# Attention scores by strips: each 128-key score matmul becomes four 32-key matmuls on column strips of the array

**Trace summary.** The page is one execution under the profiler, slowest core; times in us unless marked ns, Lnnn a source line. Parts: engine busy times, 40 slices in busy tenths (PEclk is TensorE's granted clock), DMA queues, the critical chain, the costliest instruction groups (busy, mean ns, idle before and its releaser), DMA issues.

```text
span 483.2 us, 6914 instructions
## 1 busy us (share of the span) xinstructions
PE 411.9 (85%) x2463; PEld 165.3 (34%) x2468; DVE 217.7 (45%) x440; ACT 307.5 (64%) x320; POOL 106.7 (22%) x101
## 2 busy tenths in 40 slices
PE   8985999999999999999999999999057799979500
PEld 2621222222222212222242232364023489969500
DVE  4482044214412441244157888759989222212163
ACT  2744899999999999999978989834000013312226
POOL 9200030000000000000001110101600577777602
PEclk9857999999999999999999999977659989989955
DMA  4269699424000440005311000000000048720062
GB/s 131 65 177 215 198 332 425 143 54 77 0 0 13 87 100 0 0 0 100 66 35 43 2 0 24 1 20 1 1 0 1 21 117 276 267 82 17 15 178 87
DMA packets 27005, 40.72 MB, mean 84 GB/s; under 512 B 3784, under 2 KB 16528, under 8 KB 26984
## 3 DMA queue, kind: packets, MB, share of 16 engines
q1 hardware_dynamic: 24872, 38.66, 27.9%
q0 software_dynamic: 2048, 1.72, 1.5%
q10 hardware_dynamic: 64, 0.07, 0.1%
HBM read 31.45 MB, written 9.90 MB: 86 GB/s over the span
## 4 chain that ended last, share of the span: by engine, by line
PE 63%; issue 11%; DVE 8%; ACT 7%; DMA 6%; POOL 3%; ACTq 0%; SPq 0%; POOLq 0%; DVEq 0%
PE PS L425 23%; PE PS L446 23%; ACT probs L703 4%; PE PS L606 4%; PE PS L628 2%; DMA xrow<-x_d,gidx 2%; PE PS L478 2%; POOL xrow L1263 1%; DVE xres L1158 1%; POOL routed_d L1269 1%; PE PS L611 1%; PE PS L363 1%; PE PS L629 1%; DMA shift_d<-bound 1%; DMA xT_s<-in_xT 1%
## 5 line engine op out<-in xcount | busy, mean ns | idle before, releaser
L703 ACT ACTIVATE probs<-PS 128x1536 f32<-128x1536 f32 (+1 forms) x176 | 240.5, 1412 | 29.6 <-PE PS L425 27.9
L425 PE MATMUL PS<-qst,kst 96*128 96x512 bf16 x512 | 138.7, 388 | 7.8 <-DMA qst<-shift_d 5.1
L446 PE MATMUL PS<-probs,vst 128*32 128x512 f32 x1024 | 136.7, 606 | 0.1
L425 PEld LDWEIGHTS PS<-qst,kst 96*128 96x128 bf16 x512 | 37.4, 98 | 149.2 <-ACT probs L703 101.8
L904 DVE LOAD_MASK_SELECT den<-PS x16 | 0.2, 14 | 145.1 <-PE PS L446 145.1
L761 ACT ACTIVATE sil<-PS 128x320 f32<-128x320 f32 (+1 forms) x32 | 11.8, 371 | 72.0 <-PE PS L606 69.2
L906 DVE RECIPROCAL den<-den 128x512 f32<-128x512 f32 x16 | 53.6, 3353 | 0.6
L1210 POOL COPY vst<-v_s 128x256 f32<-128x256 f32 x8 | 3.2, 401 | 184.9 <-PE PS L446 143.5
L1263 POOL DMA_INDIRECT xrow<-x_d,gidx x32 | 31.1, 971 | 38.5 <-issue 38.2
L446 PEld LDWEIGHTS PS<-probs,vst 128*32 128x32 f32 x1024 | 20.2, 108 | 55.3 <-issue 53.8
L352 PE MATMUL PS<-zero 128*128 128x512 bf16 x116 | 36.3, 476 | 2.3 <-DVE zero L787 1.5
(11 more groups left out here) (207 smaller groups left out, 378.7 us busy)
## 6 DMA issues: line engine op xcount, KB each, us to landing
ring<-in_wgroups SPq DMA_DIRECT2D x16, 960.0 KB, 7.0
kst<-kparts_d SPq DMA_DIRECT2D x24, 192.0 KB
qst<-qparts_d SPq DMA_DIRECT2D x24, 192.0 KB
kparts_d<-k_parts SPq DMA_DIRECT2D x10, 256.0 KB, 4.6
routed_d<-zero SPq DMA_DIRECT2D x8, 256.0 KB, 3.3
rt<-routed_d SPq DMA_DIRECT2D x8, 256.0 KB, 4.7
qparts_d<-q_parts SPq DMA_DIRECT2D x6, 256.0 KB, 5.5
xT_s<-in_xT SPq DMA_DIRECT2D x2, 512.0 KB, 5.2
```

The costliest lines, as they stand in the source:

```text
L425: mm = pe.matmul(PS[:, 3 * (g % 2) + k % GU, :], kst[u][:, hd, c * P:(c + 1) * P], qst[u][:, hd, ih * QH:(ih + 1) * QH], start=True, stop= ...
L446: mm = pe.matmul(PS[32 * hd:32 * hd + 32, 6 + u, :], vst[u][:, c, hd, :], probs[:, of % ERING, k % GU, :], start=(c == 0), stop=(c == BT - 1),
L703: act.activation(probs[:, g % ERING, 0:n, :], PS[:, 3 * (g % 2):3 * (g % 2) + n, :], ACT.Exp, scale=SCALE).then_inc(s["exp_done"], 1)
```

**Starting point.**

- median of 3 runs: 484.61 us
- span of the profiled execution: 483.2 us
- TensorE matmuls busy: 411.9 us (85%), 2463 instructions
- TensorE weight loads busy: 165.3 us (34%), 2468 instructions
- ScalarE busy: 307.5 us (64%)
- VectorE busy: 217.7 us (45%)
- score matmuls (line 425): 512, 138.7 us busy, from 41.3 to 305.6 us
- weighted sums (line 446): 1024 records, 136.7 us busy
- exps (line 703): 176, 240.5 us busy

**Task.**

```python
q = (x @ Wq + bq).reshape(B, S, H, Dh)          # B, S, H, Dh = 2, 1024, 16, 8
latent = x @ Wl + bl
k = (latent @ Wk + bk).reshape(B, S, H, Dh)
v = (latent @ Wv + bv).reshape(B, S, H, Dh)
scores = jnp.einsum('bihd,bjhd->bhij', q, k) * SCALE
attn = jax.nn.softmax(scores, axis=-1)
out = jnp.einsum('bhij,bjhd->bihd', attn, v).reshape(B, S, D)
out = out @ Wo + bo
...
x = _layernorm(x + _L0_attn_ref(x, ...), axis=-1)
x = _layernorm(x + _L0_ffn_ref(x, ...), axis=-1)
```

**Modification.** Each score matmul had 128 columns of keys and wrote 128 partitions. It is replaced by four matmuls with 32 columns each, which write partitions 0 to 31, 32 to 63, 64 to 95 and 96 to 127 of the same bank. All four read the same queries. Operands, values and semaphores stay the same.

```diff
                 for k in units_of(gl):
                     c, hd = k // HPG, k % HPG
-                    mm = pe.matmul(PS[:, 3 * (g % 2) + k % GU, :], kst[u][:, hd, c * P:(c + 1) * P],
-                                   qst[u][:, hd, ih * QH:(ih + 1) * QH], start=True, stop=True)
+                    for j in range(4):
+                        strip = slice(32 * j, 32 * j + 32)
+                        mm = pe.matmul(PS[strip, 3 * (g % 2) + k % GU, :], kst[u][:, hd, c * P + 32 * j:c * P + 32 * j + 32],
+                                       qst[u][:, hd, ih * QH:(ih + 1) * QH], start=True, stop=True, skip_group_check=True)
                 mm.then_inc(s["scores_ready"], 1)
```

**Predicted.** The prediction saw TensorE and ScalarE almost level, the chain of waits running through TensorE's score and weighing matmuls. Three quarters of 8.7 + 8.2 plus about 2 us of idle time, 14 us, came back, giving 471 us, between 463 and 488.

**After the run.** Change in run time: -3.1%.

The changed kernel takes 468.91 us (median of 5 runs, 468.01 to 473.78), the kernel before 484.78 us in 5 runs beside it: ratio 0.969, 95% interval 0.964 to 0.974. The forecast was 471 us.

A forecast was written before the change was run, and what follows sets the result against it.

The forecast's parts named there:

- Changing the shape costs about 0.1 us: In TensorE's loop, a switch between full array and four 32-column strips costs some 0.1 us, two in each 1.75 us.
- Four strips cost about one full matmul: In the score matmuls, four strips of 32 keys run side by side and cost about one full matmul.
- A step falls from 1.75 to about 1.50 us, and ScalarE becomes the limit: In the attention loop, a 1.75 us step becomes about 1.50 us; TensorE falls behind ScalarE, exps 1.45 us each, as limit.
- 14 us come back, three quarters of the idle time before the exps: On ScalarE, some three quarters of 8.7 + 8.2 us plus about 2 us idle before exps come back: 14 us.
- waits in the loop: ScalarE's idle time before the exps between 60 and 238 us, 8.7 us; some three quarters come back.
- waits in the last pass: ScalarE's idle time before the exps between 238 and 306 us, 8.2 us; some three quarters come back.
- waits in the first 20 us: ScalarE's idle time in the first 20 us of the attention, about 2 us; some three quarters come back.
- time of the exps themselves: ScalarE's exps in the attention, 1.45 us each, were to stay as they were.
- The way to the other side: Score units each 0.05 us slower: 512 add 25 us less slack, end near 500 us; slower by over 1% 0.15.
- Outside the attention: Everything behind 306 us was to stay as it was.

**Why the prediction was right, and where its terms were off.**

The prediction said 471 us, between 463 and 488, with 0.70 for faster by over 1%. Measured were 468.91 us, against 484.78 us before.

**The main cause.** TensorE no longer changes its tile shape, the columns of the array that a matmul takes, between scores and weighted sums. A step is three score units and four heads of weighing. With full-array scores it took 1.75 us; with strips it takes 1.51 us, since the loads of either kind start while the other kind's matmuls run. With exps cut to two of the three banks, which leaves out part of the softmax and lets TensorE set the pace in both, strips take 454.37 us and the full array 477.82 us (one run each). Scores on two halves of 64 columns, split but not of the weighing's shape, took 488.35 us against 485.1 us of the kernel before beside them, and their steps 1.76 us. With one full-array unit in each group of three, the rest by strips, the kernel took 491.05 us: two changes of shape in each group are enough to lose everything.

**Changing the shape costs about 0.1 us, and it is the shape, not the type.** Right. The prediction had its 0.1 us from the trace of the kernel before: the weighing starts 202.26 - 201.50 = 0.76 us behind the start of three score units, whose matmuls are busy for 0.82 us, and 208.77 - 207.37 = 1.40 us behind that of six. Two stretches of three hold one change from scores to weighing more than one of six and take 2 x 0.76 - 1.40 = 0.12 us more. The 0.82 us would give 0.24 us, but its end overlaps the weighing. With one full-array unit in each group, a stretch of six score units has two changes more than in the kernel before and takes 1.63 us in place of 1.40 us: 0.23 us for the two. A step with strips has two changes fewer and is 0.24 us shorter. Of this, 0.10 us lies between the first matmul of the scores and that of the weighing, 0.75 us before (202.26 - 201.51) and 0.65 us after (151.28 - 150.63), the rest between the weighing's start and the next scores'. The weight loads show it too: full-array scores leave their queue idle for 0.42 us ahead of the weighing's loads, halves for 0.41 us, strips for 0.10 us, though bf16 and float32 still alternate.

**Four strips cost about one full matmul.** Right: three units take 0.82 us either way. The total busy time of the score matmuls, 138.7 us before, is 143.1 us after.

**A step falls from 1.75 to about 1.50 us, and ScalarE becomes the limit.** Right in both, but the comparison given for it, 1.45 us for an exp against 1.50 us for a step, doesn't show it: 1.45 isn't the longer one. Three steps carry four groups, as every third has two groups of scores, so four exps have to be set against three steps. With short exps these take 96.62 - 90.73 = 5.89 us by the full array and 118.62 - 113.44 = 5.18 us by strips:

```profile
90.73 1.47 PE L425 MATMUL PS<-qst,kst 96*128 96x512 bf16 x6
96.62 1.47 PE L425 MATMUL PS<-qst,kst 96*128 96x512 bf16 x6
```

```profile
113.44 1.47 PE L427 MATMUL PS<-qst,kst 96*32 96x512 bf16 x24
118.62 1.47 PE L427 MATMUL PS<-qst,kst 96*32 96x512 bf16 x24
```

ScalarE's exps follow each other without a wait in the loop of the changed kernel. Each lasts 1.45 us, but six take 8.20 us, so they start (8.20 - 1.45) / 5 = 1.35 us apart:

```profile
149.12 8.20 ACT L705 ACTIVATE probs<-PS 128x1536 f32<-128x1536 f32 x6
```

Four exps thus need 5.40 us. That is less than TensorE needed with the full array, and more than it needs with strips. In the stretch from 120 to 160 us ScalarE is busy for 39.73 of 40 us, before for 37.48. In the loop the exps' waits for scores fell from 8.4 us (between 60 and 230 us) to 0.2 us:

```profile
ACT probs L703 <- PE PS L425: 8.4, 30, 0.3
```

```profile
ACT probs L705 <- PE PS L427: 0.2, 1, 0.2
```

**14 us come back, three quarters of the idle time before the exps.** The sum came out near the whole kernel's gain of 15.9 us, but by terms that were mis-sized and cancel; that it agrees so well is in part luck. From first to last exp the attention became 14.0 us shorter, made up as follows:

| part | forecast | measured |
|---|---|---|
| waits in the loop | three quarters of 8.7 us back | 8.7 us to 0.2 us (60 to 238 us before, 60 to 230 us after) |
| waits in the last pass | three quarters of 8.2 us back | 8.2 us to 6.2 us |
| waits in the first 20 us | three quarters of 2 us back | 1.5 us to 1.8 us |
| time of the exps themselves | stays | 240.5 us to 236.1 us busy |

The waits gave back 18.4 - 8.2 = 10.2 us, not 14. The exps gave 4.4 us that the prediction had not counted. Together that is 14.6 us; the 0.6 us over the measured 14.0 is other idle time of ScalarE, put down to no score. The 4.4 us come in the main from the same overlap: an exp ahead of which ScalarE stood idle shares no time with the exp before it, and 51 exps waited for scores before, 10 after. By an estimate, 41 times 0.10 us is 4.1 us. The prediction took 1.45 us for ScalarE's pace, 5.80 us for four exps, and so set its floor too high.

**Why the last pass kept its waits.** It has output projections between the groups, float32 matmuls on the full array, and they stand ahead of the scores in TensorE's order. The timeline after:

```profile
230.03 1.13 PE L480 MATMUL PS<-wo_s,acc 128*128 128x128 f32 x8 [0.67 <-DVE acc L919]
...
231.85 0.97 PEld L480 LDWEIGHTS PS<-wo_s,acc 128*128 128x128 f32 x8 [0.42 <-issue]
231.85 1.16 PE L480 MATMUL PS<-wo_s,acc 128*128 128x128 f32 x8
232.03 1.45 ACT L705 ACTIVATE probs<-PS 128x1536 f32<-128x1536 f32 x1 [1.89 <-PE PS L427]
232.93 0.34 PEld L427 LDWEIGHTS PS<-qst,kst 96*32 96x32 bf16 x12
...
233.88 1.45 ACT L705 ACTIVATE probs<-PS 128x1536 f32<-128x1536 f32 x1 [0.40 <-PE PS L427]
```

All of the 6.2 us lie near such projections: the six waits there are 1.89, 0.40, 0.94, 1.04, 0.65 and 1.26 us. The longest has a second reason: the first projection waited 0.67 us for sums that VectorE had still to finish, before the change 0.2 us. Beside a projection the change also saves no change of shape, by the order of the program: before, weighing by strips was followed by projection and scores on the full array and then weighing, two changes; after, the projection alone is on the full array between strips, two changes again. No run isolates that share.

**The way to the other side**, a switch paid for by the type or narrow matmuls that don't come out fast enough, with an end near 500 us, didn't come to pass. TensorE issued 2048 narrow score matmuls in place of 512 without falling behind: twelve take 0.82 us, as three did.

**Why the gain is no larger.** Between the two kernels with short exps it is 23.4 us, in the real one 15.9 us. The difference is covered by ScalarE, whose exps take 236.1 us of the 249.3 us of attention, and no faster score matmul can bring that down.

**Outside the attention** nothing is shown to come from the change, though the prediction let everything there stay. The first exp started at 42.8 us before and at 38.9 us after, in kernels whose code up to there is the same, and in the traces of the six further runs between 39.8 and 41.7 us. The part behind the last exps' start took 177.1 us before and 183.7 us after, in a second trace of the changed kernel 183.8 us, and in a variant that only swaps the order of the strips 178.1 us. The long ones show a lower clock late in the expert loop, 0.91 and 0.92 of full speed in a window where the kernel before and that variant have 1.00; what sets it is open.

**What to carry to other kernels.**

Where two kinds of matmul alternate on TensorE, look at the idle time in front of their weight loads: if both kinds' loads start only when the other's matmuls are nearly through, count the changes of tile shape and bring both to one shape, all of it, since one odd matmul per group cost as much as all of them, 491.05 us against 485.1 us. Then ask what the next engine's floor is, and take it from a stretch where its instructions follow each other without a wait, not from the length of one. A matmul of full width may be split into strips at next to no cost of time, here for 96 rows, 512 columns and bf16: 0.82 us either way.

**What the runs showed of the hardware.**

- Changing from the full array, or halves, to strips of 32 columns and back costs 0.23 to 0.25 us for the pair, at a granted clock of 1.00: steps of 1.75 and 1.76 us against 1.51 us, and 1.63 us against 1.40 us for six score units. Of the 0.24 us between 1.75 and 1.51 us, 0.10 us lies from the first matmul of the scores to that of the weighing. Changing between bf16 and float32 within one shape left the load queue idle for 0.10 us ahead of the weighing's loads, in place of 0.42 us.
- Four strips of one moving operand run side by side: twelve matmuls of 96x512 bf16 in 0.82 us, the same as three full ones.
- Their order in the program doesn't matter within a group: with three matmuls in a row for each strip, twelve took 0.84 us. Three full matmuls of about 0.38 us take 0.82 us, so they start 0.22 us apart. Had the matmuls of one strip kept that distance and all twelve started in the order of the program, they would have taken some 2 us by this estimate. With the 0.84 us measured, one of the two doesn't hold here, or the records hide it.
- ScalarE's exps of 128x1536 overlap by some 0.10 us when none has to wait: they start 1.35 us apart in a row of six (8.20 us), and last 1.45 us each.
